# A recommendation model on one core: ScalarE fetches the last table's vectors of three more tiles, and TensorE's last tile is ordered anew

**Profiler page.** The page is one execution under the profiler, slowest core; times in us unless marked ns, Lnnn a source line. Parts: engine busy times, 40 slices in busy tenths (PEclk is TensorE's granted clock), DMA queues, the critical chain, the costliest instruction groups (busy, mean ns, idle before and its releaser), DMA issues.

```text
span 553.6 us, 10568 instructions
## 1 busy us (share of the span) xinstructions
PE 519.4 (94%) x3192; PEld 441.6 (80%) x3192; DVE 270.6 (49%) x584; ACT 229.4 (41%) x505; POOL 388.2 (70%) x414
## 2 busy tenths in 40 slices
PE   3999789999999999999998989999998999989996
PEld 2788669898989888787877878798887889788875
DVE  7798774353544444353444435344442545343442
ACT  4467645343433424252533424353432435334341
POOL 6777777777777777777777777777777777777100
PEclk9999899999999999999999999999998999999999
DMA  7675743333333333333333333333333333333100
GB/s 161 167 206 127 211 88 57 53 56 55 54 55 55 58 54 55 54 57 53 55 54 55 55 55 55 55 56 55 55 53 58 53 55 56 54 54 54 20 0 2
DMA packets 21193, 37.18 MB, mean 67 GB/s; under 512 B 10913, under 2 KB 12321, under 8 KB 21137
## 3 DMA queue, kind: packets, MB, share of 16 engines
q0 software_dynamic: 13024, 26.70, 31.2%
q1 hardware_dynamic: 7872, 9.61, 6.0%
q10 hardware_dynamic: 240, 0.20, 0.1%
HBM read 36.46 MB, written 0.01 MB: 66 GB/s over the span
## 4 chain that ended last, share of the span: by engine, by line
PE 46%; POOL 32%; issue 12%; DVE 3%; DMA 3%; ACT 3%; POOLq 0%; DVEq 0%; ACTq 0%
POOL ring L401 32%; PE banks L854 14%; PE banks L795 12%; PE banks L711 7%; PE turned L729 4%; PE banks L830 3%; DMA ring<-tables,rows 3%; PE banks L804 3%; PE banks L835 2%; PE banks L813 1%; PE banks L770 1%; ACT z_rows L497 1%; ACT w_top L426 1%; DVE h L647 1%; DVE w_top L585 1%
## 5 line engine op out<-in xcount | busy, mean ns | idle before, releaser
L401 POOL DMA_INDIRECT ring<-tables,rows x407 | 387.0, 951 | 126.1 <-issue 120.7
L854 PE MATMUL banks<-w_top,z 128*128 128x512 f32 x768 | 197.1, 403 | 2.8 <-ACT z L500 1.0
L854 PEld LDWEIGHTS banks<-w_top,z 128*128 128x128 f32 x768 | 139.3, 189 | 32.7 <-ACT z L500 5.2
L795 PEld LDWEIGHTS banks<-vecs 128*123 128x123 f32 x1024 | 114.1, 188 | 2.9 <-ACT vecs L432 1.3
L795 PE MATMUL banks<-vecs 128*123 128x104 f32 x1024 | 115.0, 270 | 1.1 <-ACT vecs L432 1.1
L663 DVE COPY dots<-banks 32x208 f32<-32x208 f32 (+1 forms) x128 | 67.7, 529 | 71.6 <-PE banks L795 69.8
L432 ACT ACTIVATE vecs<-turned 128x512 f32<-128x512 f32 (+1 forms) x56 | 56.6, 1012 | 111.0 <-PE turned L729 110.7
L481 ACT ACTIVATE dots<-banks 32x208 f32<-32x208 f32 x128 | 67.9, 531 | 70.2 <-PE banks L795 68.8
L592 DVE COPY vecs<-turned 128x512 f32<-128x512 f32 (+1 forms) x56 | 56.0, 999 | 49.7 <-PE turned L729 49.1
L729 PE MATMUL turned<-ident,ring 128*128 128x128 f32 x407 | 62.9, 275 | 13.0 <-DMA ring<-tables,rows 9.0
L729 PEld LDWEIGHTS turned<-ident,ring 128*128 128x128 f32 x407 | 48.6, 142 | 24.5 <-issue 18.8
(11 more groups left out here) (72 smaller groups left out, 390.0 us busy)
## 6 DMA issues: line engine op xcount, KB each, us to landing
spare<-tables SPq DMA_DIRECT2D x1152, 0.5 KB
ring<-tables,rows POOLq DMA_INDIRECT x407, 3.4
staged<-top_w SPq DMA_DIRECT2D x12, 512.0 KB, 4.3
staged<-bot_w SPq DMA_DIRECT2D x1, 512.0 KB, 3.8
b_rows<-top_b SPq DMA_DIRECT2D x1, 512.0 KB, 5.7
w_rows<-top_w SPq DMA_DIRECT2D x1, 512.0 KB, 7.0
staged<-dense SPq DMA_DIRECT2D x6, 64.0 KB, 2.4
staged<-dense SPq DMA_DIRECT2D x3, 128.0 KB, 4.1
```

What stands on the lines that cost most here:

```text
L401: nc.gpsimd.indirect_dma_start(out=ring[:, f, :], out_offset=None, in_=table_rows, in_offset=bass.IndirectOffsetOnAxis(ap=rows[:, k, f:f + ...
L795: last = nc.tensor.matmul(dot_banks[n][0:DOT_ROWS, g // 4, g % 4 * P:g % 4 * P + 4 * TABLES], group.rearrange("p q f -> p (q f)")[:, 0:DOT ...
L854: last = nc.tensor.matmul(C[:, c, :], z0[:, zs, k, :], w_top1[:, k, ws, outputs(c)], start=at == 0, stop=at == len(products) - 1)
```

**Timings so far.**

| | before |
|---|---|
| time, median of 3 runs | 555.2 us (554.77 to 555.79) |
| the profiled execution: its time, its span | 555.26 us, 553.6 us |
| TensorE busy (matmul) | 519.4 us, 94% |
| GpSimd busy | 388.2 us, 70% |
| VectorE busy | 270.6 us, 49% |
| ScalarE busy | 229.4 us, 41% |
| mean granted TensorE clock | 0.993 of full speed |
| chain that ended last, by engine | PE 46%, POOL 32%, issue 12% |

**Computes.**

```python
x = jax.nn.relu(dense_x @ bot_w0.T + bot_b0)          # 13 -> 512
x = jax.nn.relu(x @ bot_w1.T + bot_b1)                # -> 256
x = jax.nn.relu(x @ bot_w2.T + bot_b2)                # -> 128
ly = jax.vmap(lambda W, idx: W[idx])(emb_W, lS_i)     # 26 tables, 12500 rows of 128 floats
T = jnp.concatenate([x[:, None, :], jnp.transpose(ly, (1, 0, 2))], axis=1)
Z = jnp.einsum('bid,bjd->bij', T, T)
Zflat = Z[:, _LI, _LJ]                                # the 351 pairs i > j
R = jnp.concatenate([x, Zflat], axis=1)               # 479
z = jax.nn.relu(R @ top_w0.T + top_b0)                # -> 1024
z = jax.nn.relu(z @ top_w1.T + top_b1)                # -> 1024
p = jax.nn.sigmoid(z @ top_w2.T + top_b2)
```

**Patch.** The 26th table of tiles 6, 11 and 14 is taken from GpSimd's list as well, and the nine tiles whose rows SyncE fetches are moved a little (8 for 9, 13 for 14), so that 12 tiles instead of 9 have 25 indirect DMAs. ScalarE fetches the 3 x 128 rows by itself, in groups of 4, 4, 9, 8 and 5 behind five of its steps in each phase, 30 per phase. In phase 15 part 5 of the tile before comes ahead of the last turn. In `LAST` the steps are ordered anew: the two halves of `x part` and of the second `flat part` stand apart with other steps between them, tile 15's first top layer goes to the banks that `turn` used, and the last 512 outputs of the second layer are made as two pieces of 256 columns, each with its own addition, weighing and sum.

```diff
-TILES_BY_ROW = (2, 3, 5, 7, 9, 10, 12, 14, 15)
+TILES_BY_ROW = (2, 3, 5, 7, 8, 10, 12, 13, 15)
...
+TILES_BY_ACT = (6, 11, 14)
+ROWS_BEHIND = {("pairs", 1): 4, ("flat",): 4, ("z turn", 1): 9, ("x",): 8, ("turn", 6): 5}
...
-LAST = ([s for s in PHASE if s[0] not in ("turn", "x in vecs", "x")]
-        + [("part", 5), ("part", 6), ("part", 7)])
+
+
+PHASE_15 = PHASE[:-1] + [("part", 5), PHASE[-1]]
+LAST = [("left", 6), ("dot", 0), ("dot", 1), ("dot", 2), ("dot", 3), ("left", 7), ("pairs", 0), ("pairs", 1),
+        ("x half", 0), ("flat",), ("x half", 1), ("weigh left",), ("flat part", 0), ("flat front", 1), ("z turn", 0),
+        ("flat back", 1), ("part", 0), ("z turn", 1), ("part", 1), ("part", 2), ("part", 3)] + [
+        ("piece", n) for n in range(4)]
...
+        def top0_of(i, c):
+            return turned[c][:, :, :].rearrange("p f s -> p (f s)") if i.number == NT - 1 else B[:, c, :]
+
+        def piece_of(e):
+
+            return (C[:, 1, 0:TOP // 4], B[:, 0, 0:TOP // 4])[e]
...
-                    if f == BY_ROW and k in TILES_BY_ROW:
+                    if f == BY_ROW and k in TILES_BY_ROW + TILES_BY_ACT:
...
+            act_numbers = [act.alloc_register(f"act_number{n}") for n in range(max(ROWS_BEHIND.values()))]
+            fetched = [0]
+
+            def fetch_rows(count):
+
+                nth, first = divmod(fetched[0], P)
+                if nth == len(TILES_BY_ACT):
+                    return
+                if fetched[0] == 0:
+                    act.wait_ge(list_step, 4)
+                end = min(first + count, P)
+                act.load(act_numbers[0:end - first], row_at[TILES_BY_ACT[nth]:TILES_BY_ACT[nth] + 1, first:end])
+                for p, number in zip(range(first, end), act_numbers):
+                    at = bass.RuntimeValue.of_register_unchecked(
+                        number, min_val=0, max_val=(TABLES * ROWS - 1) * ROW_BYTES)
+                    nc.scalar.dma_start(spare_act[p:p + 1, nth, :].bitcast(mybir.dt.uint8),
+                                        table_bytes[0:1, bass.ds(at, ROW_BYTES)]).then_inc(rows_by_act[nth], 16)
+                fetched[0] += end - first
...
-                    elif kind == "flat part":
+                    elif kind in ("flat part", "flat back"):
                         act.wait_ge(top0_filled, i.count(2, n[0] + 1))
-                        nc.scalar.activation(z_rows[:, n[0], :], B[:, n[0], :], ACT.Relu).then_inc(z_kept, 1)
+                        nc.scalar.activation(z_rows[:, n[0], :], top0_of(i, n[0]), ACT.Relu).then_inc(z_kept, 1)
                     elif kind == "z turn":
                         act.wait_ge(zt_filled, i.count(2, n[0] + 1))
                         nc.scalar.activation(z0_of(n[0], 0), zt_in(n[0]), ACT.Copy).then_inc(zt_high, 1)
+                    if (kind, *n) in ROWS_BEHIND and (i.number > 0 or kind in ("x", "turn")):
+                        fetch_rows(ROWS_BEHIND[(kind, *n)])
...
-                phase(PHASE, Tile(n), Tile(n - 1))
+                phase(PHASE_15 if n == NT - 1 else PHASE, Tile(n), Tile(n - 1))
...
-            nc.scalar.activation(probs_last[:, :], sums[:, 1:2], ACT.Sigmoid, bias=half_logit[:, :])\
+            act.wait_ge(half_logit_made, 2)
+            act.wait_ge(weighed_made, 2 * NT + 1)
+            nc.scalar.activation(probs_last[:, :], sums[:, 2:3], ACT.Sigmoid, bias=half_logits[:, 1:2])\
...
+            def weigh_piece(e, i):
+
+                some = slice(e * (TOP // 4), (e + 1) * (TOP // 4))
+                dve.wait_ge(top1_filled, i.count(2, 2 + e))
+                nc.vector.tensor_tensor(piece_of(e), piece_of(e), b1_rows[:, 1, some], ALU.add)\
+                  .then_inc(hidden_made, 1)
+                dve.wait_ge(hidden_made, i.count(2, 2 + e))
+                nc.vector.scalar_tensor_tensor(
+                    weighed[:, some], piece_of(e), 0.0, w2_rows[:, 1, some],
+                    ALU.max, ALU.mult, accum_out=sums[:, 1 + e:2 + e]).then_inc(weighed_made, 1)
...
-                    elif kind == "part" and n[0] == 7:
-                        weigh(1, i)
+                    elif kind == "piece" and n[0] % 2 == 1:
+                        weigh_piece(n[0] // 2, i)
+                        if n[0] == 1:
+                            dve.wait_ge(half_logit_made, 1)
+                            dve.wait_ge(weighed_made, i.count(2, 2))
+                            nc.vector.tensor_tensor(half_logits[:, 1:2], half_logits[:, 0:1], sums[:, 1:2], ALU.add)\
+                              .then_inc(half_logit_made, 1)
...
-                lacking = k.nth_by_row + k.by_row if u == NU - 1 else 0
+                by_row, by_act = k.by_row and u == NU - 1, k.by_act and u == NU - 1
+                lacking = k.nth_by_row + k.by_row + k.nth_by_act + k.by_act if u == NU - 1 else 0
                 pe.wait_ge(gathered[u], k.count(16 * count, 16 * (count - lacking)))
                 if by_row:
                     pe.wait_ge(rows_by_sp[k.nth_by_row % PLACES], 16 * P * (k.nth_by_row // PLACES + 1))
+                if by_act:
+                    pe.wait_ge(rows_by_act[k.nth_by_act], 16 * P)
                 for c in range(count):
                     row_of = ring[:, first + c, :]
+                    if by_act and first + c == BY_ROW:
+                        row_of = spare_act[:, k.nth_by_act, :]
...
-            def x_part():
-                for c in range(2):
-                    split_product(B[:, c, :], [(x[:, 0, :], x[:, 1, :])], [parts_of(w_top0, 0, outputs(c))],
-                                  last=False)
-
-            def flat_part(c, i):
+            def x_part(i, c):
+                split_product(top0_of(i, c), [(x[:, 0, :], x[:, 1, :])], [parts_of(w_top0, 0, outputs(c))], last=False)
+
+            def flat_part(c, i, terms=slice(0, 9)):
 
                 chunks = [flat_a[:, :, 0, :], flat_a[:, :, 1, :], flat_b]
-                for k, values in enumerate(chunks):
-                    for s in range(2):
-                        nc.tensor.matmul(B[:, c, :], values[:, 0, :], w_top0[:, s, 1 + k, outputs(c)],
-                                         start=False, stop=False)
-                if c == 0:
-                    pe.wait_ge(flat_low, i.count(2, 2))
-                for k, values in enumerate(chunks):
-                    last = nc.tensor.matmul(B[:, c, :], values[:, 1, :], w_top0[:, 0, 1 + k, outputs(c)],
-                                            start=False, stop=k == 2)
-                last.then_inc(top0_filled, 1)
+                every = ([(k, values[:, 0, :], s) for k, values in enumerate(chunks) for s in range(2)]
+                         + [(k, values[:, 1, :], 0) for k, values in enumerate(chunks)])
+                for n, (k, values, s) in list(enumerate(every))[terms]:
+                    if n == 6 and c == 0:
+                        pe.wait_ge(flat_low, i.count(2, 2))
+                    last = nc.tensor.matmul(top0_of(i, c), values, w_top0[:, s, 1 + k, outputs(c)],
+                                            start=False, stop=n == 8)
+                if terms.stop == 9:
+                    last.then_inc(top0_filled, 1)
...
+            def top1_piece(j):
+
+                some = slice(j // 2 * (TOP // 4), (j // 2 + 1) * (TOP // 4))
+                for at in range(j % 2 * 12, j % 2 * 12 + 12):
+                    k, zs, ws = products[at]
+                    last = nc.tensor.matmul(piece_of(j // 2), z0[:, zs, k, :], w_top1[:, k, ws, outputs(1)][:, some],
+                                            start=at == 0, stop=at == len(products) - 1)
+                if j % 2 == 1:
                     last.then_inc(top1_filled, 1)
...
+                    elif kind == "x half":
+                        if n[0] == 0:
+                            pe.wait_ge(x_high, i.count(1, 1))
+                            pe.wait_ge(x_low, i.count(1, 1))
+                        x_part(i, n[0])
...
+                    elif kind == "flat front":
+                        flat_part(n[0], i, slice(0, 4))
+                    elif kind == "flat back":
+                        flat_part(n[0], i, slice(4, 9))
...
+                    elif kind == "piece":
+                        if n[0] == 0:
+                            pe.wait_ge(weighed_made, i.count(2, 0))
+                        top1_piece(n[0])
```

More of the change, by code:

```diff
@@ L119, in __init__ @@
         self.by_row = number in TILES_BY_ROW
+        self.by_act = number in TILES_BY_ACT
         self.nth_by_row = sum(t < number for t in TILES_BY_ROW)
+        self.nth_by_act = sum(t < number for t in TILES_BY_ACT)
     def count(self, each, plus):
@@ L176, in dlrm @@
         spare = sb("spare", [P, PLACES, D], F32)
+        spare_act = sb("spare_act", [P, len(TILES_BY_ACT), D], F32)
         row_at = sb("row_at", [NT, P], I32)
@@ L185, in dlrm @@
         weighed = sb("weighed", [P, TOP // 2], F32)
-        sums = sb("sums", [P, 2], F32)
+        sums = sb("sums", [P, 3], F32)
         b1_rows = sb("b1_rows", [P, 2, TOP // 2], F32)
```

(36 more changed lines are left out.)

**Effect.** The kernel now needs 1.8% more time.

The changed kernel takes 564.83 us (median of 4 runs, 563.96 to 566.59) against 555.07 us: ratio 1.0179, 95% interval 1.0164 to 1.0194. It is slower by 9.8 us, where 550.5 us was forecast.

What follows compares the result with a forecast made beforehand. GpSimd's list of gathers was taken to set the pace of the second half. From 555.2 us, 3.7 for three gathers fewer and 1.0 for the end were subtracted, giving 550.5 us, range 549.3 to 552.4.

Steps and rivals of the forecast that it cites:

- GpSimd's gathers set the pace: Second half: GpSimd's gathers take 1.25 us each; three fewer bring the last rows 3.7 us earlier, all reaching the end.
- the new end gives 1.0 us: After the last rows: filled waits of 0.52 and 0.25 us, 0.7 us from narrower last pieces, less 0.4 us.
- ScalarE's fetches cost 0.42 us each: ScalarE's 384 issues: 0.42 us each (0.85 for two), about 12.7 us in a phase.
- the fetches stand where ScalarE is idle: Each phase: issues fill ScalarE's idle time; some copies come a few tenths later, absorbed by TensorE's waiting for rows.
- The case named against the forecast: Four issues behind the second pairs step delay TensorE 1.7 us in 13 phases: 8 us beyond slack, about 559 us; slower: 0.04.

**Why the prediction was wrong.**

The main cause: ScalarE works through its program in order, and the fetches (a register load for each group, then one issue per row) stand in front of copies that TensorE needs (the copies of turned rows waited 56.9 us for "issue"). With all of them TensorE took 32.0 us per phase, where its own pace is 29.9 us: a hold-up of 2.1 us, 27 us in 13 phases. Only some 14 us were free: waiting for rows had put TensorE 17.5 us behind its own pace before, and three gathers fewer take 3.7 of these. The 13 us beyond that are nearly the whole distance between the 564.8 us measured and the 550.5 forecast. The fetches alone, with the old end, gave 565.6 us against 554.76; the new end alone gave 554.26; without the eight fetches behind the x step, and one tile fewer for ScalarE, the kernel took 551.61 us.

- That GpSimd's gathers set the pace, and that each one left out brings the rows 1.25 us earlier: right. With three fewer the last gather began at 509.38 us instead of 514.21, and TensorE had no wait for rows left. In the kernel with 22 fetches per phase and none behind the x step, TensorE waited for rows again, and two gathers fewer and the new end gave 3.15 us, where 2 x 1.25 and the 0.5 us measured for the end make 3.0.
- That the new end gives 1.0 us: the direction was right, the size about twice what was measured. Alone it gave 0.5 us (0.2 to 1.4 by its interval). The last addition and weighing fell from 0.70 and 0.69 us to 0.43 and 0.42.
- That ScalarE's fetches cost 0.42 us each, some 12.7 us in a phase: mis-sized, and it put the register loads at nothing. An issue took 0.32 us, but ahead of each group stands a register load. In the stretch from 285 to 308 us, 0.77 us passed to the first issue of a group of four, 0.94 us to that of the eight and 1.66 us to that of the nine. The five groups took 4.7, 3.7, 2.7, 2.2 and 2.0 us there, 15.3 us together, some 4.5 of them for the loads.
- That the fetches stand where ScalarE is idle, that copies come later only by tenths, and that TensorE's waiting absorbs it: this is the step that failed. The idle time was real, but it was waiting time ahead of work that falls due at a set moment. Two groups, 8.4 us with the loads, stood in the 9 to 10 us between ScalarE's last step for z and the next products, together with the copies of the rows turned in that time. TensorE waited 14.0 us there in 12 phases (and 1.1 us at the start, as before the change), 3.9 us ahead of flat part 0, and some more for the products' banks. The loads that had been left out turned the scale: with one register load per phase, behind the flat step, the wait ahead of the products was back to 1.1 us. In the two phases in which that one load took 2.39 us instead of 6.64, TensorE kept its own pace of 29.9 us with 28 issues in each; that kernel as a whole, with the long loads, took 574.75 us.
- The case named against the forecast, four issues that delay TensorE by 1.7 us per phase and give about 559 us, was of the right kind. It had the wrong place (ahead of flat part 0, where 3.9 us in all were waited), too small a hold-up (2.1 us per phase was measured), and a chance of 0.04.

Whether a single group would be harmless in its place was not settled. With the eight fetches left out behind pairs and flat, TensorE still waited 13.3 us ahead of the products, and yet the kernel took only 552.82 us: 31.28 us per phase, 18 us behind TensorE's own pace in all, where some 15 were free with two gathers fewer.

The Trainium skill says on the page "DMA: Bandwidth & Descriptors" (Issuing engines are not separate DMA queues) that starting DMAs on several engines saves only the sequencer's time to initiate them, "which is usually small relative to the DMA itself". For rows of 512 bytes this case shows the other end: the 384 DMAs moved 0.2 MB, TensorE never waited for their data after the change, and the 15.3 us per phase in which ScalarE loaded row numbers and initiated them decided.

**What to carry to other kernels.**

Before giving an engine's idle time to DMA issues, don't add up the idle time; take each gap, subtract the register load and the issues, and ask whether the instruction behind the gap still starts when the bottleneck needs it. What may be lost is the waiting that the bottleneck has anyway (here some 14 us, or 1.1 us per phase), and the hold-ups of all gaps and phases count against it together. Then use only part of the gaps: 22 fetches per phase made this kernel 3.15 us or 2.2 us faster than it had been, depending on which eight were left out; 30 made it 9.8 us slower. And see where each register load begins, as the next section shows; no run has all 30 fetches with every load at a fast start.

**What the runs showed of the hardware.**

The time of a register load grows with the numbers, and it depends on where in the tile's 128 numbers it begins. The source view of three loads (count: duration ns min/median/max): ScalarE's in the kernel with one load per phase, where most loads read 29 or 30 numbers; SyncE's in the changed kernel, where most read 32; and ScalarE's in the changed kernel, which read 3 to 9.

```profile
L453 ACTq TENSOR_LOAD <-row_at x15: 742/6642/6658, 71.4 to 493.1; - x15
```

```profile
L347 SPq TENSOR_LOAD <-row_at x39: 708/2147/2186, 17.2 to 476.9; - x39
...
L448 ACTq TENSOR_LOAD <-row_at x65: 492/1105/2167, 71.0 to 489.1; - x65
```

That looks like a difference of the engines: 0.22 us per number on ScalarE (6.64 / 30) and 0.07 on SyncE (2.15 / 32). The single records show something else. Of ScalarE's loads of 30 numbers, the two that began at number 0 or 60 took 2.39 us, 0.08 us per number; those that began at 9, 17, 30, 39, 47, 69, 77 or 90 took 6.64 to 6.66. In the changed kernel eight numbers took 0.75 to 0.84 us when the load began at a multiple of four, and 1.95 to 2.02 us when it did not; for four numbers it was 0.49 to 0.50 us against 1.09 to 1.22. SyncE's loads all begin at a multiple of four. So in these runs the start decides, and not the engine. Why it does, the runs do not show.

The Trainium skill, "Runtime: NRT & Kernel Launch" (Instruction fetch mechanics), gives about 200 ns per register, even in bulk; the loads that it describes come from HBM, while the row numbers lie in SBUF here. ScalarE's long loads are near that figure; the loads of 30 and 32 numbers that begin at a multiple of four are some three times as fast on both engines, and there the measurement decides.
